# Cross-attention and mixture of experts on one core: the dense half as straight code, blank rows at fixed places, tiles aligned to each expert's last row, and halves of expert weights added by GpSimd

**Profiler page.** The page is one execution under the profiler, slowest core; times in us unless marked ns, Lnnn a source line. Parts: engine busy times, 40 slices in busy tenths (PEclk is TensorE's granted clock), DMA queues, the critical chain, the costliest instruction groups (busy, mean ns, idle before and its releaser), DMA issues.

```text
span 901.3 us, 22390 instructions
## 1 busy us (share of the span) xinstructions
PE 769.8 (85%) x5549; PEld 676.3 (75%) x5550; DVE 664.3 (74%) x2291; ACT 612.0 (68%) x1722; POOL 582.3 (65%) x704
## 2 busy tenths in 40 slices
PE   4999999999999999999975878777777899777760
PEld 3777788888888888888863867677765899776760
DVE  4788999999999999999983767676763566455540
ACT  3788889999999999999970545455552565455440
POOL 3267766666666666666662577777775577777775
PEclk9999999999999999999996899999999899999995
DMA  6425556666665666666515799989985999999942
GB/s 205 153 82 160 159 180 203 219 228 200 223 228 196 231 218 200 230 215 205 190 49 169 234 306 302 307 282 311 309 295 203 323 392 352 302 290 292 310 168 76
DMA packets 138485, 207.27 MB, mean 230 GB/s; under 512 B 39718, under 2 KB 75049, under 8 KB 138185
## 3 DMA queue, kind: packets, MB, share of 16 engines
q1 hardware_dynamic: 113740, 131.56, 46.7%
q0 software_dynamic: 24448, 74.14, 22.0%
q10 hardware_dynamic: 256, 1.08, 0.4%
HBM read 89.91 MB, written 118.97 MB: 232 GB/s over the span
## 4 chain that ended last, share of the span: by engine, by line
PE 53%; DMA 14%; issue 12%; POOL 9%; DVE 5%; SPq 4%; ACT 1%; POOLq 0%; DVEq 0%; ACTq 0%
PE ps_q L707 12%; PE ps_att L673 7%; POOL out_rows L636 6%; PE ps_mg L729 5%; DMA row_in<-bins 5%; DMA bins<-row_in,put_at 4%; PE ps_mg L695 4%; DMA out_rows<-xh,put_at 3%; PE ps_h2t L717 3%; PE ps_kv L661 3%; PE ps_kv L663 3%; PE ps_kv L662 3%; PE ps_ht L687 3%; POOL bins L636 3%; SPq L495 2%
## 5 line engine op out<-in xcount | busy, mean ns | idle before, releaser
L636 POOL DMA_INDIRECT bins<-row_in,put_at x143 | 141.5, 990 | 68.1 <-issue 38.8
L636 POOL DMA_INDIRECT out_rows<-xh,put_at x143 | 145.0, 1014 | 56.6 <-issue 38.4
L621 POOL DMA_INDIRECT bins<-rows x128 | 128.0, 1000 | 75.9 <-POOL rows L614 50.3
L707 PE MATMUL ps_q<-h_t,wq 128*128 128x256 f32 x512 | 132.3, 381 | 0.0
L579 POOL TENSOR_TENSOR c_rest<-c_sb,c_head 128x240 fp32r<-128x240 f32 x64 | 44.3, 692 | 106.2 <-DVE x L1137 102.6
L707 PEld LDWEIGHTS ps_q<-h_t,wq 128*128 128x128 f32 x512 | 92.5, 191 | 15.5 <-ACT h_t L934 0.4
L828 PE MATMUL ps_q<-we_head,row_head 128*128 x288 | 88.4, 307 | 9.7 <-DVE row_rest L1277 9.7
L1304 DVE SCALAR_TENSOR_TENSOR row_in<-row_in 128x256 f32<-128x256 f32 x144 | 63.4, 481 | 33.8 <-ACT row_in L994 32.4
L594 POOL TENSOR_TENSOR x_beta<-xh,beta_sb 128x512 f32<-128x512 f32 x64 | 81.9, 1279 | 1.2 <-DVE x L1137 1.2
L830 PE MATMUL ps_q<-we,row_head 128*128 x288 | 81.7, 284 | 0.0
L829 PE MATMUL ps_q<-we_head,row_rest 128*128 x288 | 81.6, 283 | 0.0
(11 more groups left out here) (179 smaller groups left out, 2436.4 us busy)
## 6 DMA issues: line engine op xcount, KB each, us to landing
bins<-zeros SPq DMA_DIRECT2D x48, 768.0 KB, 4.5
row_in<-bins SPq DMA_DIRECT2D x128, 260.0 KB
row_in<-bins SPq DMA_DIRECT2D x160, 132.0 KB
xh<-in_x SPq DMA_DIRECT2D x64, 256.0 KB
c_sb<-in_ctx_t SPq DMA_DIRECT2D x64, 120.0 KB
we<-in_we_t SPq DMA_DIRECT2D x8, 512.0 KB, 6.3
bins<-row_in,put_at POOLq DMA_INDIRECT x143, 4.1
out_rows<-xh,put_at POOLq DMA_INDIRECT x143, 4.5
```

What stands on the lines that cost most here:

```text
L621: pool.indirect_dma_start(out=bins[0], in_=r[:, t, :], out_offset=bass.IndirectOffsetOnAxis(ap=r[:, t, POS_COL:POS_COL + 1].bitcast(I32), ...
L636: pool.indirect_dma_start(out=bins[1] if k == 0 else out, in_=row_in[:, t, :] if k == 0 else y[:, t, :], out_offset=bass.IndirectOffsetOnA ...
L707: mm = pe.matmul(ps_q[dc][:, 0:S], wq[:, c, dc * P:(dc + 1) * P], h_t[:, c, :, :], start=(c == 0), stop=(c == KC - 1))
```

**Starting point.**

| | us |
|---|---|
| median of 3 runs | 903.47 |
| the runs | 901.72 to 903.67 |
| the profiled execution's own time | 903.09 |
| its span of records | 901.3 |
| TensorE busy, matmul and weight load | 769.8 (85%) and 676.3 (75%) |
| VectorE busy | 664.3 (74%) |
| ScalarE busy | 612.0 (68%) |
| GpSimd busy | 582.3 (65%) |
| indirect scatters of the dense half, 128 | 128.0 busy |
| indirect scatters of the expert halves, 143 + 143 | 141.5 and 145.0 busy |

**Computes.**

```python
def _L0_xattn_ref(encoder_seq, decoder_seq, ...):      # B 64, T_dec 256, T_enc 120, D 256, 16 heads of 16
    q = (decoder_seq @ Wq.T + bq); k = (encoder_seq @ Wk.T + bk); v = (encoder_seq @ Wv.T + bv)
    kv = jnp.einsum('bthd,bthe->bhde', k, v)           # no softmax over tokens
    att = jnp.einsum('bqhd,bhde->bqhe', q, kv) * scale
    return layer_norm(att + decoder_seq, ln_gamma, ln_beta)

def _L0_ffn_ref(tokens, gate_w, expert_w, expert_b):   # E 16 experts of 256 x 256
    weights = jax.nn.softmax(jnp.einsum('bsh,eh->bse', tokens, gate_w), axis=-1)
    top2_w, top2_idx = jax.lax.top_k(weights, 2)
    y = jax.nn.relu(jnp.einsum('nh,edh->ned', flat, expert_w) + expert_b[None, :, :])
    ...                                                # the two selected y, weighted by top2_w, added

x = x + _L0_xattn_ref(ctx_1024, _layernorm(x), ...)
x = x + _L0_ffn_ref(_layernorm(x), ...)
```

**Patch.**

- **No loop in the dense half.** All steps are written out; `Batch` has no loop variable any more, and waits for which the loop had no condition are conditioned. The two `settle` of VectorE and that of GpSimd in the dense half go; that in `put` stays. The rows in the instruction stream grow from 1798 to 2847 on TensorE, 821 to 1748 on VectorE, 723 to 1467 on ScalarE, 298 to 514 on GpSimd and 300 to 407 on SyncE.
- **Weight halves.** GpSimd adds the two halves of each piece into `we_sum`, in its steps 1 to 8 behind `x_beta`; TensorE sums the columns with one fp32 matmul instead of two.
- **Blank rows at fixed places.** `fill`, `pads` and `pad_at` go. In step 7 SyncE writes blank rows to both ends of every region of `bins[0]`, with the experts' first rows moved inward by `PAD`. A tile's position is counted from an expert's last row backward, so that it is the first tile that reaches into the blank rows. The table's shifts are computed from the final counts; the two instructions for `pad_at` and one other are gone.
- **The start of the expert halves.** SyncE reads 4 offsets, issues 4 loads, then reads the other 12. TensorE reads its offsets ahead of the first transposes of each half. `WARM_TABLE` is 16, `WARM_LOADS` 20.

```diff
-LEAD, LOOPS = 12, (NB - 4 - 12) // U
+LEAD, FILLS, FACTS = 12, 48, 8
-WARM_TABLE, WARM_LOADS, WARM_BOUNDARY = 12, 14, 36
+WARM_TABLE, WARM_LOADS, WARM_BOUNDARY = 16, 20, 36
...
-def dense_steps(eng, step, low, high):
-    for s in range(low, LEAD):
-        step(Batch(None, s))
-    with eng.Fori(0, LOOPS) as i:
-        for j in range(U):
-            step(Batch(i, LEAD + j))
-    for s in range(LEAD + LOOPS * U, high):
-        step(Batch(None, s))
+def dense_steps(step, low, high):
+    for s in range(low, high):
+        step(Batch(s))
...
+        low = V - count if count > V // 2 else 0
+        eng.load(regs[low:low + count], table[row:row + 1, bass.ds(i * V - half * P + low, count)])
...
                 if step == LEAD - 5:
                     sp.wait_ge(s_const, 2)
-                    blocks = pads.rearrange("(e p) d -> p e d", p=P)
...
+                    regions = bins[0][0:SPARE, :].rearrange("(r n) d -> n r d", n=REGION)
+                    facts = pad_facts[:, 0].rearrange("p (r o) d -> p r o d", o=2)
+                    for o, ends in enumerate((regions[0:PAD], regions[REGION - PAD:REGION])):
+                        sp.dma_start(ends[:, :, 0:D], zeros[:, 0:D].unsqueeze(1).to_broadcast([P, E // 2, D])
+                                     ).then_inc(s_init, 16)
+                        sp.dma_start(ends[:, :, D:ROW], facts[:, :, o, :]).then_inc(s_init, 16)
...
-            fill(sp, 0, E // 2)
             for n in range(4):
                 sp.wait_ge(s_row[n], 32 * (NB // 4))
+            sp.wait_ge(s_init, 2 * 16 * (E // 4 + 2))
             sp.wait_ge(s_table, 1)
...
-                firsts = first_rows(k, i)
                 first_trip = isinstance(i, int) and i == 0
-                if first_trip:
-                    sp.wait_ge(s_padw, E * 16)
+                firsts = first_rows(k, i, V // 4 if first_trip else V)
                 for j in range(PAIRS):
                     if not first_trip:
                         sp.wait_ge(s_put[j], put_count(k, i, j))
+                    elif 2 * j == V // 4:
+                        firsts += first_rows(k, i, V - V // 4)
...
+                if s.c >= 1:
+                    for n in pieces(s.c - 1, 1):
+                        pool.wait_ge(s_we[n], 16)
+                        if n >= 2:
+                            pool.wait_ge(s_wsum, n - 1)
+                        pool.tensor_tensor(we_sum[:, n % 2], we[:, 0, piece(n)], we[:, 1, piece(n)],
+                                           ALU.add).then_inc(s_whalf, 1)
...
-                    settle(pool, s_passed[1])
                     for t in range(NT):
                         pool.indirect_dma_start(
...
             def sum_columns(n, b):
-                pe.wait_ge(s_we[n], 16)
+                pe.wait_ge(s_whalf, n + 1)
...
-                for c in range(KC):
-                    mm = pe.matmul(ps_fold, minus_ones[:], we[:, c, piece(n)], start=False, stop=(c == KC - 1))
-                mm.then_inc(s_wsum, 1)
+                pe.matmul(ps_fold, minus_ones[:], we_sum[:, n % 2], start=False, stop=True).then_inc(s_wsum, 1)
...
             def multiply(k, i):
-                at = offsets(k, i)
+                at = first_at if isinstance(i, int) and i == 0 else offsets(k, i)
...
+                first_at = offsets(k, 0)
                 for j in range(2):
                     transpose_rows(k, 0, j)
...
-            fill(act, E // 2, E)
...
                 if f.exists():
                     dve.wait_ge(s_sc, f.times(1, 1))
-                    settle(dve, s_passed[0])
                     top_values(f)
                 if f.exists():
                     dve.wait_ge(s_top, f.times(1, 1))
-                    settle(dve, s_passed[0])
                     top_indices(f)
...
-            dve.tensor_copy(sh[:, :, :, 0], bp[:, :, :, 0])
+            dve.tensor_scalar(sh[:, :, :, 1], ends[:, :, :, 1], -1.0, 1.0, ALU.mult, ALU.add)
             for k in range(2):
-                dve.scalar_tensor_tensor(out=sh[:, k, :, 1], in0=tp[:, k, :, 1], scalar=float(P),
-                                         in1=bp[:, k, :, 1], op0=ALU.mult, op1=ALU.add)
+                dve.scalar_tensor_tensor(out=sh[:, k, :, 0], in0=tp[:, k, :, 0], scalar=-float(P),
+                                         in1=ends[:, k, :, 0], op0=ALU.mult, op1=ALU.add)
```

191 lines of the change are left out of this document (80 added, 111 removed).

**Effect.** The edit saved 0.76% of the run time.

The changed kernel takes 896.15 us (median; 894.06 to 896.48), the kernel before 902.6 on the same chip (901.33 to 903.67). The ratio is 0.9924, with a 95% interval of 0.9902 to 0.9946. The forecast was 894.8, with a range of 891.0 to 901.2. The profiled execution took 894.06; its span is 892.1 us against 901.3.

A forecast was written before the change was run, and what follows sets the result against it. TensorE was taken to bound the dense steps, with GpSimd close behind in weight steps. Terms of -2.1, -1.4, -4.4 and -0.8 sum to -8.7 us from 903.09: 894.4 profiled, 894.8 as median; range 891.0 to 901.2.

The forecast's parts named there:

- Weight halves, forecast -2.1: Straight-line weight steps: TensorE saves 0.86 us a step, GpSimd gains a 1.24 us addition; -2.1 us together.
- It would get in there, VectorE would be ahead from then on, and GpSimd's 9.06 would set the pace: Weight steps 5 to 8: `gaps` passes before GpSimd's rest subtraction, so steps take 9.06 us, +0.26 each.
- rival 1: Weight steps 4 to 8: VectorE misses the border in all five; part +3.1 us, total 900.0; chance 32%.
- rival 2: Weight steps: GpSimd's addition is hidden and TensorE sets the steps; part -6.2 us, total 890.7; chance 6%.
- No loop, forecast -1.4: Dense half: five back edges at 0.19 us give -0.95, the loop's end 0.4; -1.4 us together.
- Between the halves, forecast -4.4: First border: pad transfers gone, first load 4.5 us earlier, first scatter 3.6 to 5.1 earlier, taken as 4.4.
- transposes at about 490.3: First border: TensorE's offset read follows keep-warm matmuls ending near 489.2, so transposes start at 490.3 instead of 493.46.
- Second border, forecast -0.8: Between first and second expert half: the offset read leaves the place between transposes and products; -0.8 us (0 to -0.9).
- third (instruction supply): 48 formerly looped steps: fetching instructions anew delays each by 0.25 us, +12 us, total 906.8; chance 7%.
- fourth: First border: the first scatter moves by only 1 to 2 us, landing late and clock low; total 897.5; chance 9%.
- fifth: First border brings nothing, something other than pads releasing the loads, and rival 1 holds; total 904.6; chance 4%.
- 0.06 us: Weight steps: margin by which `gaps`, due at 3.07 us, beats GpSimd's border at 3.13; decides between forecast and rival 1.

The follow-up runs named there:

- b_straight: The kernel before with only its dense half written out instead of looped; 902.26 us, ratio 1.0024 to the kernel before.

**Why the prediction was right, and where it was not.**

The time was right to 1.4 us, and that is partly luck. The difference was forecast at -8.7 and measured at -6.45. The weight halves came out 4 to 5 us worse than forecast and the border of the halves 2 us better, so that these two misses cancel in part; and the kernel before ran at 902.6 here, 0.9 under the 903.47 from which the forecast counted.

**Weight halves, forecast -2.1, measured +1.8 to +2.8.** The step that failed is "It would get in there, VectorE would be ahead from then on, and GpSimd's 9.06 would set the pace". `gaps` did get in, 3.03 us after `c_rest` where 3.07 was forecast. The mechanism was applied to one instruction only. The next one reads two tensors from SBUF as well, some 0.1 us behind, and there GpSimd's rest subtraction had started. In the kernel before the two stand at 82.13 and 82.23, both past GpSimd's subtraction, the second by VectorE's timeline:

```profile
82.23 0.20 DVE L1056 TENSOR_TENSOR gaps<-top 128x2 f32<-128x2 f32 x1
```

A list of all VectorE instructions of that kind, with GpSimd's borders beside them, would have raised the question whether the pair can pass between two long GpSimd instructions. The steps became 9.5 to 9.7, which was rival 1's price (9.8) by another way than its own (a missed border). The first steps were right (7.83, 7.94 and 7.95 for 7.94; three where I had counted two). Behind the halves I had counted 7.9 a step; it is 8.34 and 8.36, since the rest subtraction alone still holds the pair, until 4.3 us after `c_rest`.

One figure of the sum doesn't follow from its own terms: with GpSimd's time free, seven steps at -0.86 and -2.4 for the last three give -8.4 and not -6.2, so rival 2 should have stood at 888.5 instead of 890.7.

**No loop, forecast -1.4, measured -1.2.** The five back edges are right. The reading of the loop's end was wrong in its cause: GpSimd's 2.13 us stay. What the exit cost, 0.34 (7.12 to 6.78), was next to the forecast's 0.4. `settle` was counted at nothing on GpSimd, and on VectorE only as 0.1 us of margin; where VectorE bounds, a step without it is 0.15 to 0.2 shorter (8.56 to 8.35, 8.50 to 8.36), and the last steps before the border 0.5 in all (attend 62 to the last count, 20.81 to 20.33). With `settle` and without the loop, in `b_straight`, these are 8.57, 8.50 and 20.79, so by elimination it is most likely `settle`.

**Between the halves, forecast -4.4, measured -6.4.** The first load was right: 4.5 earlier by forecast, 4.4 by the trace (4.2 to 5.3 in all traces of this code). The term that was mis-sized is TensorE's way from there. The forecast placed its offset read behind the last keep-warm matmul, "transposes at about 490.3"; the read started at 487.2, right with the table, while the 20 matmuls that stand ahead of it in the stream ran on until 490.9. So it cost nothing (1 us where it was put back behind the transposes), and the transposes came 4.4 us earlier and not 3.2. The product followed 2.15 us later, as forecast (2.1 to 2.5), and the clock stayed up and gave 1.2 us (5.53 to 4.30 from product to scatter), where I had taken part of 1.1. The copies that were put back show the sum from the other side: 3.3 to 4.4 for the transfers, some 1.7 for the clock. The table was where it was forecast (27.8 after attend 62) by chance, as that varies by 1.2 with the keep-warm matmuls.

**Second border, forecast -0.8, measured -0.8 to -1.3.** Right.

**The rivals.** The second (addition hidden) and third (instruction supply) are refuted: steps of 9.6 for the one, 50 steps of 6.70 with twice the packets for the other. The Trainium skill (Runtime: NRT & Kernel Launch, Instruction fetch mechanics) says that straight code is fetched ahead; the trace agrees. It gives a taken branch a price only when the target isn't in the fetched window, a condition that the prediction named and then didn't apply when it counted a fetch for every back edge. Here nothing was fetched: the trace of the kernel before has no instruction packet from 170 to 446 us, across four of the back edges, and no more than 0.19 went with each. The fourth and fifth are refuted by the first load, the first scatter (6.4 earlier) and the copies. The chance of 42% for a forecast that hung on 0.06 us was too high next to 32% for a rival that named the right size; both lay in the range.

**What stays open:** the pause of 2.13 us at one scatter, the longer fourth steps with the addition on VectorE, what sets the moment at which the keep-warm matmuls reach their full pace, how a hold can begin before the record of the GpSimd instruction, and what makes the first expert half take 184 to 190 us from one execution to the next.
